# Channel attention: key norms inverted in columns and spread by TensorE, 64-wide scores and mixing, scale and maximum inside the exponential

## Reference, cut to the part that the change touches

The kernel computes four gated layers over 16 sequences of 256 tokens with 128 channels. The change lies in the attention of the fourth layer: 16 heads of 64 channels, attention between channels and not between tokens.

## Time and profile before

| | before |
|---|---|
| time, median of 3 executions (range) | 2583.26 us (2579.65 to 2584.02) |
| profiled execution, its time / its span | 2582.83 us / 2581.1 us |
| mean granted TensorE clock | 0.845 of full |
| TensorE matmuls busy | 1895.5 us (73%) |
| VectorE busy | 1345.6 us (52%) |
| ScalarE busy | 723.8 us (28%) |
| GpSimd busy | 498.9 us (19%) |
| first and last score product of the stage (VectorE) | 1906.0 and 2181.3 us |

### The profile page before, as it was taken

The page is one execution under the profiler, slowest core; times in us unless marked ns, Lnnn a source line. Parts: engine busy times, 40 slices in busy tenths (PEclk is TensorE's granted clock), DMA queues, the critical chain, the costliest instruction groups (busy, mean ns, idle before and its releaser), DMA issues. The chain is left out here.

```text
span 2581.1 us, 44803 instructions
## 1 busy us (share of the span) xinstructions
PE 1895.5 (73%) x17806; PEld 1346.3 (52%) x17806; DVE 1345.6 (52%) x2631; ACT 723.8 (28%) x1158; POOL 498.9 (19%) x545
## 2 busy tenths in 40 slices
PE   4597950999987176079993999999368887376994
PEld 2375620777755165046773566666346666254552
DVE  5454379566615010334545344444588887693343
ACT  1543220355530033123440222222233333011222
POOL 0221010133310533600001000000200000055884
PEclk9699975799965599578995999999588889588997
DMA  1000000000012254100001000000000000104555
GB/s 39 4 3 11 0 4 2 2 2 3 3 43 75 70 134 124 32 19 2 3 2 53 1 1 1 0 0 0 34 1 1 1 1 1 45 0 116 111 112 110
DMA packets 79333, 75.01 MB, mean 29 GB/s; under 512 B 15673, under 2 KB 63425, under 8 KB 79041
## 3 DMA queue, kind: packets, MB, share of 16 engines
q1 hardware_dynamic: 62016, 46.91, 6.0%
q0 software_dynamic: 17152, 25.75, 5.0%
HBM read 51.38 MB, written 21.25 MB: 28 GB/s over the span
## 5 line engine op out<-in xcount | busy, mean ns | idle before, releaser
L2475 DVE TENSOR_TENSOR f2e_prod<-f2e_upp,f2e_silu 128x512 f32<-128x512 f32 x136 | 94.1, 692 | 214.1 <-PE f2e_weightp L2427 195.1
L1535 DVE TENSOR_REDUCE a_tops<-a_top 128x6 f32<-128x768 f32 x128 | 122.6, 958 | 93.1 <-PE a_top L1368 93.1
L2438 PEld LDWEIGHTS f2e_downp<-f_down,f2e_h 128*128 128x128 f32 x1088 | 142.9, 191 | 49.7 <-issue 45.2
L2461 ACT ACTIVATE f2e_silu<-f2e_gatep 128x512 f32<-128x512 f32 x136 | 81.2, 597 | 295.3 <-PE f2e_gatep L2421 295.3
L2438 PE MATMUL f2e_downp<-f_down,f2e_h 128*128 128x128 f32 x1088 | 143.3, 275 | 0.5 <-DVE f2e_h L2482 0.5
L175 POOL TENSOR_TENSOR x_sb<-x_sb,g_sb 128x512 f32<-128x512 f32 x24 | 38.7, 1643 | 532.5 <-DVE g_sb L184 532.5
L2421 PE MATMUL f2e_gatep<-xnT_sb,f_gate 128*128 (+1 forms) x272 | 140.2, 597 | 1.5 <-ACTq L2454 1.5
L2424 PE MATMUL f2e_upp<-xnT_sb,f_up 128*128 (+1 forms) x272 | 139.5, 595 | 0.0
L1444 ACT ACTIVATE a_probs<-a_score 128x768 f32<-128x768 f32 x128 | 103.8, 811 | 112.0 <-PE a_score L1358 112.0
L219 PE MATMUL n_turned<-ident,xn_sb 128*128 128x128 f32 x128 | 30.4, 397 | 141.9 <-DVE xn_sb L200 141.9
L1502 POOL TENSOR_SCALAR_AFFINE_SELECT a_probs<-a_probs 128x512 f32<-128x512 f32 x128 | 81.2, 634 | 216.6 <-ACT a_probs L1444 216.6
(11 more groups left out here) (494 smaller groups left out, 4879.1 us busy)
## 6 DMA issues: line engine op xcount, KB each, us to landing
f3e_w_gate<-in_f_gate SPq DMA_DIRECT2D x16, 256.0 KB
f3e_w_up<-in_f_up SPq DMA_DIRECT2D x16, 256.0 KB
f3e_w_down<-in_f_down SPq DMA_DIRECT2D x16, 256.0 KB
f1e_x<-f_sorted_x SPq DMA_DIRECT2D x24, 128.0 KB, 2.5
f_sorted_y<-f1e_y SPq DMA_DIRECT2D x24, 128.0 KB
f_w<-in_f_w SPq DMA_DIRECT2D x1, 2048.0 KB, 7.9
f_sorted_x<-xn_sb SPq DMA_DIRECT2D x1, 2048.0 KB
f_rows<-f_w SPq DMA_DIRECT2D x1, 2048.0 KB
```

The source lines that it names most:

```text
L1535: nc.vector.tensor_reduce(tops[:, :, lo:lo + 2].rearrange("p a c -> p c a"), banks.rearrange("p c (a k) -> p c a k", k=P), AX.X, ALU.max)\
L2438: ins = nc.tensor.matmul(down_ps[k][:, t, :], h[b][:, t * P:(t + 1) * P], w_sb["down"][:, q, :], start=(q == 0 and t == 0), stop=(q == UNI ...
L2461: nc.scalar.activation(silu[b][:, :], gate_ps[b][:, :], ACT.Silu).then_inc(S["silu"], 1)
L2475: nc.vector.tensor_tensor(prod[b][:, :], up_ps[b][:, :], silu[b][:, :], ALU.mult).then_inc(S["prod"], 1)
```

```diff
...
-        rk, rq = sb(f"{name}_rk", [P, PAIRS, hd]), sb(f"{name}_rq", [P, PAIRS])
-        rk_root, rq_root = sb(f"{name}_rkroot", [P, PAIRS, hd]), sb(f"{name}_rqroot", [P, PAIRS])
+        root, inverse = (sb(f"{name}_{w}", [P, 2, PAIRS]) for w in ("root", "inverse"))
+        rq = [sb(f"{name}_rq{k}", [P, PAIRS]) for k in range(2)]
+        rk = sb(f"{name}_rk", [P, PAIRS, hd])
-        attn = [sb(f"{name}_attn{k}", [P, PAIRS, P]) for k in range(2)]
+        norm_ps = tq_ps[:, 0, 0:2 * PAIRS]
...
-            for k in range(2):
-                ins = nc.gpsimd.memset(attn[k][:, :, :], 0.0)
-            ins.then_inc(S["zero"], 1)
+            pool.wait_ge(S["w"], 16 * len(loads))
+
+            def squares_k(i, k):
+                pool.wait_ge(S["tk"], i + 1)
+                if i:
+                    pool.wait_ge(S["norms"], i)
+                nc.gpsimd.tensor_tensor(sq_k[:, :, :], tk[k][:, :, :], w_k[:, :, :], ALU.mult).then_inc(S["sqk"], 1)

             def copy_x(i, k):
                 pool.wait_ge(S["out"], i)
                 pool.wait_ge(S["gram"], i * 2 + 2)
                 nc.gpsimd.tensor_copy(xT_b[:, :], xT[:, bass.ts(i, SEQ)]).then_inc(S["xTb"], 1)

-            unrolled_pipeline([(copy_x, 0)], BATCH)
+            unrolled_pipeline([(copy_x, 4), (squares_k, 1)], BATCH)
...
             def scores(i, k):

                 dve.wait_ge(S["simp"], i + 1)
+                dve.wait_ge(S["rk"], i + 1)
+                nc.vector.tensor_tensor(logit[:, :, :], pair_ps[:, :, 0:hd], rk[:, :, :], ALU.mult)\
+                    .then_inc(S["logit"], 1)
+                dve.wait_ge(S["logit"], i + 1)
+                nc.vector.tensor_reduce(top[:, :], logit[:, :, :], AX.X, ALU.max).then_inc(S["chain"], 1)
+                dve.wait_ge(S["chain"], i * 2 + 1)
                 dve.wait_ge(S["r"], i + 1)
-                for r in halves:
-                    ins = nc.vector.tensor_tensor(logit[r, :, :], pair_ps[r, :, r], rk[r, :, :], ALU.mult)
-                ins.then_inc(S["logit"], 1)
-                dve.wait_ge(S["logit"], i + 1)
-
-                def wide(a):
-                    return a[:, :].unsqueeze(2).broadcast_to([P, PAIRS, hd])
-
-                nc.vector.tensor_tensor(logit[:, :, :], logit[:, :, :], wide(rq), ALU.mult).then_inc(S["chain"], 1)
-                dve.wait_ge(S["chain"], i * 3 + 1)
-                nc.vector.tensor_reduce(top[:, :], logit[:, :, :], AX.X, ALU.max).then_inc(S["chain"], 1)
-                dve.wait_ge(S["chain"], i * 3 + 2)
-                nc.vector.tensor_tensor(logit[:, :, :], logit[:, :, :], wide(top), ALU.subtract).then_inc(S["chain"], 1)
+                nc.vector.scalar_tensor_tensor(top[:, :], top[:, :], -1.0, rq[k][:, :], ALU.mult, ALU.mult)\
+                    .then_inc(S["chain"], 1)

             def squares(i, k):
                 dve.wait_ge(S["tkq"], i + 1)
-                dve.wait_ge(S["norms"], i)
+                if i:
+                    dve.wait_ge(S["norms"], i)
                 nc.vector.tensor_tensor(sq_q[:, :, :].rearrange("p a b -> p (a b)"),
                                         tq_ps[:, :, :].rearrange("p a b -> p (a b)"),
-                                        w_q[:, :, :].rearrange("p a b -> p (a b)"), ALU.mult)
-                dve.wait_ge(S["tk"], i + 1)
-                ins = nc.vector.tensor_tensor(sq_k[:, :, :], tk[k][:, :, :], w_k[:, :, :], ALU.mult)
-                ins.then_inc(S["sq"], 1)
+                                        w_q[:, :, :].rearrange("p a b -> p (a b)"), ALU.mult).then_inc(S["sq"], 1)
...
-                dve.wait_ge(S["up"], i + 1)
-                for r in halves:
-                    ins = nc.vector.tensor_tensor(attn[k][r, :, r], logit[r, :, :],
-                                                  total[r, :].unsqueeze(2).broadcast_to([hd, PAIRS, hd]), ALU.mult)
-                ins.then_inc(S["attn"], 1)
+                if i >= 2:
+                    dve.wait_ge(S["up"], i + 1)
+                nc.vector.tensor_tensor(attn[k][:, :, :], logit[:, :, :],
+                                        total[:, :].unsqueeze(2).broadcast_to([P, PAIRS, hd]), ALU.mult)\
+                    .then_inc(S["attn"], 1)
...
             def inverse_norms(i, k):
                 dve.wait_ge(S["roots"], i + 1)
-                nc.vector.tensor_scalar(rk_root[:, :, :], rk_root[:, :, :], 1e-12, None, ALU.max)
-                nc.vector.tensor_scalar(rq_root[:, :], rq_root[:, :], 1e-12, None, ALU.max).then_inc(S["clip"], 1)
+                nc.vector.tensor_scalar(root[:, :, :], root[:, :, :], 1e-12, None, ALU.max).then_inc(S["clip"], 1)
                 dve.wait_ge(S["clip"], i + 1)
-                nc.vector.reciprocal(rk[:, :, :], rk_root[:, :, :])
-                nc.vector.reciprocal(rq[:, :], rq_root[:, :]).then_inc(S["inv"], 1)
+                if i:
+                    dve.wait_ge(S["spread"], i)
+                nc.vector.reciprocal(inverse[:, :, :], root[:, :, :]).then_inc(S["inv"], 1)
                 dve.wait_ge(S["inv"], i + 1)
-                nc.vector.tensor_tensor(rq[:, :], rq[:, :], temp[:, :], ALU.mult).then_inc(S["r"], 1)
+                if i >= 2:
+                    dve.wait_ge(S["exp"], i - 1)
+                nc.vector.tensor_tensor(rq[k][:, :], inverse[:, 0, :], temp[:, :], ALU.mult).then_inc(S["r"], 1)
...
+            def spread(i, k):
+
+                pe.wait_ge(S["inv"], i + 1)
+                if i:
+                    pe.wait_ge(S["rk"], i)
+                for p in range(PAIRS):
+                    for r in halves:
+                        ins = nc.tensor.matmul(rk_ps[r, p, :], inverse[r, 1, p:p + 1].broadcast_to([hd, hd]),
+                                               on.ident[r, r], start=True, stop=True)
+                ins.then_inc(S["spread"], 1)
+
             def sims(i, k):
                 pe.wait_ge(S["tk"], i + 1)
                 pe.wait_ge(S["u"], i)
                 pe.wait_ge(S["logit"], i)
                 for p in range(PAIRS):
-                    ins = nc.tensor.matmul(pair_ps[:, p, :], w_q[:, p, :], tk[k][:, p, :], start=True, stop=True)
+                    for r in halves:
+                        ins = nc.tensor.matmul(pair_ps[r, p, 0:hd], w_q[:, p, r], tk[k][:, p, r], start=True, stop=True)
                 ins.then_inc(S["simp"], 1)
...
                 for p in range(PAIRS):
-                    ins = nc.tensor.matmul(pair_ps[:, p, :], attn[k][:, p, :], w_out[:, p, :], start=True, stop=True)
+                    for r in halves:
+                        ins = nc.tensor.matmul(pair_ps[r, p, :], attn[k][r, p, :], w_out[r, p, :], start=True,
+                                               stop=True)
...
             def norms(i, k):
                 pe.wait_ge(S["sq"], i + 1)
+                pe.wait_ge(S["sqk"], i + 1)
                 pe.wait_ge(S["roots"], i)
-                for half, r in enumerate(halves):
-                    nc.tensor.matmul(rk_ps[r, :, :], on.ones[:, 0:hd], sq_k[:, :, r], start=True, stop=True)
-                for p in range(PAIRS):
-                    ins = nc.tensor.matmul(tq_ps[:, 0, p:p + 1], sq_q[:, p, :], on.ones[:, 0:1], start=True, stop=True)
+                for n, sq in enumerate((sq_q, sq_k)):
+                    for p in range(PAIRS):
+                        c = n * PAIRS + p
+                        ins = nc.tensor.matmul(norm_ps[:, c:c + 1], sq[:, p, :], on.ones[:, 0:1], start=True, stop=True)
                 ins.then_inc(S["norms"], 1)
...
-            unrolled_pipeline([(sims, 3), (norms, 2), (count_all(0), 1), (mix, 4), (gram_w, 1), (count_all(1), 1),
+            unrolled_pipeline([(sims, 3), (spread, 3), (norms, 2), (count_all(0), 1), (mix, 4), (gram_w, 1), (count_all(1), 1),
                                (gram_of, 0), (fold, 4), (output, 4)], BATCH)
...
             def exps(i, k):
-                act.wait_ge(S["chain"], i * 3 + 3)
-                nc.scalar.activation(logit[:, :, :], logit[:, :, :], ACT.Exp).then_inc(S["exp"], 1)
+                act.wait_ge(S["chain"], i * 2 + 2)
+                for p in range(PAIRS):
+                    ins = nc.scalar.activation(logit[:, p, :], logit[:, p, :], ACT.Exp, scale=rq[k][:, p:p + 1],
+                                               bias=top[:, p:p + 1])
+                ins.then_inc(S["exp"], 1)
+
+            def copy_rk(i, k):
+                act.wait_ge(S["spread"], i + 1)
+                act.wait_ge(S["logit"], i)
+                nc.scalar.activation(rk[:, :, :], rk_ps[:, :, :], ACT.Copy).then_inc(S["rk"], 1)
...
             def roots(i, k):
                 act.wait_ge(S["norms"], i + 1)
-                act.wait_ge(S["r"], i)
-                nc.scalar.activation(rk_root[:, :, :], rk_ps[:, :, :], ACT.Sqrt)
-                nc.scalar.activation(rq_root[:, :], tq_ps[:, 0, 0:PAIRS], ACT.Sqrt).then_inc(S["roots"], 1)
+                act.wait_ge(S["inv"], i)
+                nc.scalar.activation(root[:, :, :].rearrange("p n a -> p (n a)"), norm_ps, ACT.Sqrt)\
```

(15 more changed lines are left out.)

## The result

The change made the kernel slower: 2593.52 us (median of 5 executions, 2592.86 to 2599.86) against 2582.80 us for the kernel before in executions taken between them, a ratio of 1.0048 with a 95% interval of 1.0034 to 1.0063. The forecast was 2546 us, 2522 to 2574.

The account below looks back on a forecast made before the run. The prediction took TensorE's own work, no longer VectorE, to bound the kernel. Its terms summed to -1.9 us a turn, about -31 us in 16 turns, with perhaps another 6 us from filling and draining: 2546 us, between 2522 and 2574.

Parts of the forecast that it names:

- VectorE is no longer the bound: In the channel attention stage, VectorE, busy 87.64 of 100 us, stops being a bound; TensorE's own work becomes it.
- The added passes: On TensorE each turn: one-column norms +1.95 us, +1.0 net of the old key norms, and spreading about +1.3.
- -0.5 together: Scores and mixing matmuls on TensorE: passes double at a smaller tile, taken as -0.5 us a turn for both.
- The way to a slower kernel that the forecast named: 64-wide passes cost 0.122 us each; spreading, scores, mixing 3.9 us each, turn about 24, kernel about 2663; slower 0.10.
- The wait goes (-1.94) and with it the slow stretch (-0.70 and -1.09): TensorE's 1.94 us wait before mixing vanishes; mixing then gets 0.70 us shorter and the next projection 1.09 us, each turn.
- Filling and draining: Shorter VectorE links while the stage's pipeline fills and drains give perhaps another 6 us.

## Why the forecast gain did not come and the kernel got slower

The forecast was that VectorE stops being the bound, TensorE's wait ahead of mixing goes, and with it the stretch behind the wait in which TensorE runs slowly: 1.9 us less in each of 16 turns and some 6 us less while the pipeline fills and drains. The main cause of the missing gain is TensorE's clock: behind the one-column norm passes (matmuls that sum squares by streaming a single column of ones) it fell to 1.2 GHz in every steady turn, as it had before the change, and a turn went only from 19.44 to 19.28 us. That the kernel came out slower is due to filling and draining (up to the third start of the scores, and from the fourteenth on), which cost 12.5 us.

- **VectorE is no longer the bound: right.** Its busy time fell from 87.64 to 50.50 of 100 us, and the wait of 1.94 us ahead of mixing is gone from the steady turns.
- **The added passes: about right.** The one-column norms take 1.95 us more at the full clock, as forecast. Spreading takes 1.15 us (forecast 1.3), and scores fell from 1.95 to 1.15 us. The forecast of "-0.5 together" for scores and mixing was met by the scores alone (-0.8); mixing at the full clock takes 1.96 us. The way to a slower kernel that the forecast named, 64-wide passes that do not overlap and take 0.122 us each, did not occur: they took 0.036 us each.
- **"The wait goes (-1.94) and with it the slow stretch (-0.70 and -1.09)": the step that failed.** Nearly all of the forecast gain of a turn, 1.79 of 1.93 us, was this slow stretch. The wait went, the slow stretch stayed and grew. Mixing took 3.5 to 3.7 us in place of about 2, and the key projection 2.0 to 3.0 us. In one such turn the granted clock went from 1.00 to 0.50 with TensorE's records covering the time without a gap. The Trainium skill (TensorE: Matmul & The Clock Gate, section "What's actually happening") ties the lower clock to how busy TensorE has been of late. The profile's busy share did not show it here: it was whole while the clock fell (3.20 of 3.20 us at a granted clock of 0.64).
- **What let the clock fall were the one-column norm passes.** With 64 columns of ones streamed through the same sixteen norm matmuls and nothing else changed, they took as long (1.95 to 2.00 us for eight of them), the granted clock was 1.00 in the steady turns in place of 0.86, mixing took 1.96 us, the turn fell from 19.28 to 16.63 us and the kernel took 2558.4 us, 0.9891 of the kernel before (0.9874 to 0.9907). The forecast blamed the wait for the slow stretch of the kernel before. That was wrong as well: with 128 columns in its eight query norm matmuls the wait stayed at 1.93 us, yet mixing took 2.02 us in ten of eleven turns, the turn fell from 19.44 to 17.50 us and that kernel to 0.9899 (0.9883 to 0.9916). So the low clock had cost 1.94 us a turn before the change, and it cost 2.65 us after it.
- **So most of the forecast gain was not the change's to give.** With the clock kept up on both sides, the kernel before and the kernel after take 2559.5 and 2558.4 us, a difference inside their intervals. A turn is shorter by 0.87 us (17.50 to 16.63), 9.6 us in eleven turns, and filling and draining take 7.7 us of that back.
- **Filling and draining, forecast to give 6 us, cost 12.5 us (3.0 and 9.5)**, which makes the sign. The eight exponentials of 64 columns, 2.76 us against 0.63 for a single one, are off the path in a steady turn, but stand ahead of TensorE's next step in the last ones. With one exponential in place of eight the changed kernel came to 1.0021 of the kernel before (1.0007 to 1.0036) at an unchanged turn, some 7 us less; with 64-column norm passes in both, one exponential took it from 0.9891 to 0.9871, some 5 us less. The intervals of each pair overlap, and both pairs point the same way. Some of that was clock again: behind a wait of 3.36 us in place of 1.23 a fold took 3.44 us in place of 2.05. Where the clock was kept up, filling and draining took 121.0 us before the change, 128.7 us after it and 120.9 us after it with one exponential. This suggests that some 7.7 of the 12.5 us came with the eight exponentials and the other 4.8 us with the low clock. It is not shown, as these are single executions and executions of one kernel differ by 10 us and more. Moving the key squares back to VectorE brought the first scores 2 us sooner (43.2 to 41.3 us) and no measurable time.

## What to carry to other kernels

Read the granted clock beside TensorE's busy share: a stretch of passes that each stream one column looked fully busy here and was followed by work at half speed. Here sixteen matmul records took about as long as their weight loads (1.95 and 1.86 us), so streaming 64 or 128 columns in place of one cost next to nothing; the clock stayed up, which was worth 24 us in the kernel before and 35 us in the changed one. A gain forecast from slow rows must say what made them slow, and test it, before it is put into the sum.

## What the runs showed of the hardware that was not expected

- Sixteen records (eight float32 matmuls) with 128x128 weights took 1.95 us with 1 column, 1.95 to 2.00 us with 64 and 2.05 us with 128 columns streamed, at the full clock.
- Matmuls in 64-wide tiles overlapped well: 32 records of scores or spreading in 1.15 us (0.036 us each), mixing at full clock 1.96 us (0.061 us each).
- VectorE's scaling of tokens by a vector and a second tensor, 0.61 us for two instructions alone, took 2.79 us while GpSimd's product of 2.35 us ran beside it. It happened three times, all while the pipeline filled (2.79, 2.73 and 2.86 us); in the eleven steady turns the scaling starts after the product has ended and takes 0.60 us. The Trainium skill (GPSIMD Engine Reference, section "Specifications") says that the two engines share their SBUF interfaces and that VectorE instructions with two SBUF inputs contend; the trace agrees, with these numbers.
- GpSimd multiplied two 128x1024 float32 tiles in 2.36 us, VectorE in 1.22 us.
